# Moving the five stores of keys and values to a later place in the queue of SyncE

**Profile.** One profiled execution on the slowest core, in us unless ns is written; L12 is line 12 of the kernel. 1 busy time (PEld: TensorE's weight loads), 2 busy tenths in 40 slices (PEclk: granted clock), 3 DMA queues, 4 the chain that ended last, 5 costly groups with the idle time before them and its releaser, 6 DMA issues.

```text
span 1369.0 us, 27539 instructions
## 1 busy us (share of the span) xinstructions
PE 1244.9 (91%) x10264; PEld 868.0 (63%) x10264; DVE 1053.6 (77%) x2097; ACT 1052.0 (77%) x1886; POOL 614.5 (45%) x488
## 2 busy tenths in 40 slices
PE   7756899989999999999999999999999999988974
PEld 5322665658666776658666776658666776657863
DVE  4787459995889769985899669995899669994565
ACT  3444768888887978888887978888887877877655
POOL 0032025572455526562455526562455526462563
PEclk9967999999999999999999999999999999999997
DMA  7554423434254345433354335433354334431001
GB/s 246 156 88 108 91 49 72 93 70 98 53 119 80 71 78 93 102 71 93 71 108 79 77 71 93 102 70 93 72 107 78 81 75 78 78 52 42 32 1 62
DMA packets 323156, 114.81 MB, mean 84 GB/s; under 512 B 302416, under 2 KB 309456, under 8 KB 320848
## 3 DMA queue, kind: packets, MB, share of 16 engines
q1 hardware_dynamic: 323024, 113.06, 39.2%
HBM read 26.66 MB, written 18.87 MB: 33 GB/s over the span
## 4 chain that ended last, share of the span: by engine, by line
PE 60%; ACT 15%; DVE 11%; issue 6%; DMA 3%; POOL 2%; SPq 1%; ACTq 0%; DVEq 0%; POOLq 0%
PE ps L387 19%; PE ps L402 11%; PE ps L286 11%; PE ps L335 7%; ACT spent L776 4%; PE ps L414 3%; PE ps L304 2%; PE ps L422 2%; ACT z L850 2%; DMA x2T<-xr 2%; ACT z L858 2%; DVE xr L1827 2%; DVE z L1939 1%; DVE z L1927 1%; ACT xoT L815 1%
## 5 line engine op out<-in xcount | busy, mean ns | idle before, releaser
L2851 POOL TENSOR_TENSOR h<-z,h 128x512 f16<-128x512 f32 x186 | 234.6, 1271 | 385.5 <-DVE h L1918 385.5
L387 PE MATMUL ps<-x2T,W 128*128 128x256 f16 x3072 | 351.1, 273 | 6.6 <-ACT Y L837 4.0
L387 PEld LDWEIGHTS ps<-x2T,W 128*128 128x128 f16 x3072 | 297.4, 98 | 56.9 <-issue 8.8
L402 PE MATMUL ps<-h,W 128*128 128x256 f16 x2232 | 273.0, 280 | 6.4 <-POOL h L2851 6.2
L402 PEld LDWEIGHTS ps<-h,W 128*128 128x128 f16 x2232 | 221.7, 101 | 54.5 <-issue 13.7
L2844 POOL TENSOR_TENSOR prob<-prob,rc 128x512 f32<-128x512 f32 x128 | 140.1, 1117 | 104.2 <-DVE rc L1863 104.2
L335 PE MATMUL ps<-WO,xoT 128*128 128x512 f16 x768 | 180.1, 385 | 5.0 <-DVE xoT L1874 5.0
L286 PE MATMUL ps<-xoT,WQ 128*128 128x512 f16 x768 | 174.3, 380 | 0.7 <-issue 0.5
L1827 DVE TENSOR_TENSOR xr<-ps,xr 128x512 f16<-128x512 f32 x128 | 87.8, 686 | 82.9 <-ACT xr L764 82.6
L2860 POOL TENSOR_TENSOR z<-Y,coup 128x512 f32<-128x512 f32 x62 | 100.2, 1616 | 83.5 <-ACT coup L885 69.7
L850 ACT ACTIVATE z<-z,b_col 128x256 f32<-128x256 f32 x248 | 113.2, 500 | 30.7 <-DVE z L1939 30.6
(11 more groups left out here) (159 smaller groups left out, 2064.2 us busy)
## 6 DMA issues: line engine op xcount, KB each, us to landing
xin<-x SPq DMA_DIRECT2D x16, 1024.0 KB, 5.5
out<-ot SPq DMA_DIRECT2D x64, 256.0 KB, 2.5
factor_rows<-coup SPq DMA_DIRECT2D x186, 0.5 KB, 2.1
pT<-pr SPq DMA_TRANSPOSE x128, 3.2
wq_s<-wq SPq DMA_DIRECT2D x1, 1024.0 KB, 5.9
wk_s<-wk SPq DMA_DIRECT2D x1, 1024.0 KB, 10.4
ctx_s<-ctxT SPq DMA_DIRECT2D x4, 256.0 KB, 10.3
wv_s<-wvT SPq DMA_DIRECT2D x1, 1024.0 KB, 10.9
```

The lines of the kernel that those rows point to most:

```text
L387: mm = e.matmul(ps[:, BANK_F[L], at * LBLK:(at + 1) * LBLK], w, v, start=(n == 0), stop=(n == 3 * C - 1))
L402: mm = e.matmul(ps[:, BANK_F[L], m * LBLK:(m + 1) * LBLK], w, v, start=(c + m + a == 0), stop=(c == C - 1 and m == C2 - 1 and a == 2))
L2851: e.tensor_tensor(h1[L][:, LO, pair(n)], z[L][:, pair(n)], h1[L][:, HI, pair(n)], ALU.subtract).then_inc(lg[L]["lo1"], 1)
```

**Starting point.**

| what | value |
|---|---|
| median of 3 runs | 1371.53 us (1369.87 to 1373.86) |
| the profiled execution's own time | 1371.05 us |
| its span in the trace | 1369.0 us |
| TensorE busy | 1244.9 us (91%) |
| VectorE busy | 1053.6 us (77%) |
| ScalarE busy | 1052.0 us (77%) |
| stretch 58 to 76 us: TensorE busy, granted clock, DMA share | 4.08 of 18 us, 0.67, 0.79 |
| stretch 76 to 104 us: VectorE busy, TensorE's granted clock | 26.71 of 28 us, 0.74 |
| stretch 104 to 128 us: DMA share | 0.59 |
| stretch 200 to 1369 us: TensorE busy | 1094.84 of 1169 us |

**Reference program.**

```python
# x: (8, 1024, 512), ctx_1024: (8, 64, 512), 16 heads of 32
q = layernorm(x)
qh = phase_sync(split_heads(q @ Wq.T + bq))
kh = phase_sync(split_heads(ctx @ Wk.T + bk))
vh = split_heads(ctx @ Wv.T + bv)
attn = softmax(einsum('bhqd,bhkd->bhqk', qh, kh) / sqrt(32))
x = x + merge_heads(einsum('bhqk,bhkd->bhqd', attn, vh)) @ Wo.T + bo
y = layernorm(x)
gf = global_net(y.mean(axis=1, keepdims=True))
out = y
for _ in range(3):
    tf = coupling_net(out)
    coupling = 0.1 + adaptive_range * (0.7 * gf + 0.3 * tf - 0.5) * 2.0
    out = out + coupling * twist(out)
return x + out
```

**Patch.** The call that issues the five stores moves, in SyncE's order, from behind the first transpose of the second block of batch 0 to behind the last transpose of the probabilities of batch 0. Nothing else is touched.

```diff
             kv_load(0)
             x_turn(0, 0, 1, 0)
-            kv_store(0)
             x_turn(0, 0, 1, 1); x_turn(0, 0, 1, 2); x_turn(0, 0, 1, 3)
             load_late(0, 4)
             p_turn(0, 0, 0); p_turn(0, 1, 0); p_turn(0, 0, 1); p_turn(0, 1, 1); p_turn(0, 2, 0); p_turn(0, 2, 1)
             p_turn(0, 3, 0); p_turn(0, 3, 1); p_turn(0, 4, 0); p_turn(0, 4, 1); p_turn(0, 5, 0); p_turn(0, 5, 1)
             p_turn(0, 6, 0); p_turn(0, 7, 0); p_turn(0, 6, 1); p_turn(0, 7, 1)
+            kv_store(0)
             load_next(0, 0)
             x_turn(0, 1, 0, 0); x_turn(0, 1, 0, 1); x_turn(0, 1, 0, 2); x_turn(0, 1, 0, 3)
             kv_load(1)
```

**Effect.** Run time stayed within half a per cent, down by 0.38%.

The changed kernel takes 1366.74 us (median of 14 runs, 1363.50 to 1369.85), the kernel before 1371.89 us (14 runs beside it, 1368.87 to 1376.20). The ratio is 0.9962 with a 95% interval of 0.9950 to 0.9975: 5.2 us less, between 3.4 and 6.9. Timed once more, on another occasion, the ratio was 0.9962 again (0.9941 to 0.9982).

What follows compares the result with a forecast made beforehand. The prediction took a chain through SyncE's order as the bound there, not TensorE or memory. A 6.3 us win less 0.5 us for traffic gave -5.8 us, 1365.7 us, with 8 chances in 10 for 1362.0 to 1369.5.

Steps and rivals of the forecast that it cites:

- The wait falls away, 6.3 us: Last tile of the second block, batch 0: ScalarE reaches it at 65.50 instead of 71.83 us, winning 6.3 us.
- Why the transpose was late: Second transpose of the second block: the five stores occupy SyncE from 60.09 to 66.20 us, so it is issued behind them.
- Issuing at the new place still fits: Between last transpose of probabilities and load of x: stores cost SyncE 6.1 us, against 9.95 us of slack after that load.
- The traffic at the new place, 0.5 us: Stores and load of x in flight beside last transpose of probabilities and first ones into x2T: 0.5 us taken off.
- Kept to the end, as TensorE has no other idle time: From batch 0's softmax to the kernel's end: the sum of -5.8 us stays, TensorE having no other idle time to lose it.
- The strongest way to a slower kernel: Stores' traffic delays four transposes into x2T by 2.3 us each: +2.9 us, 1374.4 us; slower by over 0.3% given 0.03.

**Why the prediction was right.**

The main cause of the 5.2 us: five stores stood in SyncE's order ahead of a transpose whose landing frees the buffer that ScalarE has to fill before the softmax of the first batch, and ScalarE idled 6.32 us for it. With the stores behind the last transposes of probabilities that wait is gone in both profiles of the changed kernel; ScalarE wrote the tile in question 6.30 and 5.43 us earlier, counted from the first transpose of the block.

- **The wait falls away, 6.3 us: the wait right, the size only once.** The prediction said that ScalarE would reach the tile when its normalization ends and win 6.3 us, and took it that the first transpose still releases ScalarE 3.2 us after its issue. In the first profile it did so after 3.4 us, and the tile came at 65.04 us, right behind the normalization at 65.01. In the second profile of the same kernel the first transpose, with the second one in flight beside it, took 5.4 us, and ScalarE won 5.43 us. Two other runs with these transposes back to back (one with extra matmuls, one with the load of x moved) wrote the tile 7.74 and 7.73 us after the first transpose, near the 7.67 of the second profile and not the 6.80 of the first.
- **Why the transpose was late: half right.** The prediction put all of the wait down to SyncE, busy for 6.1 us with issuing, and held that the memory did not bind there. With 2 MB stored at the old place and only 1.0 us of issuing the transpose was issued 5.1 us earlier but landed only 9.2 us after its issue, and ScalarE still waited 4.96 us. With SyncE held up as long but no store in flight it waited 4.46 us. The transpose was kept back twice over, by its issue and by the stores' bytes ahead of it in the queue, and the two mostly overlap; since the change takes both away, the wait fell away though the reason given was too narrow. None of these runs, nor the one with the values' stores alone put back (4.08 us of waiting), had a time clear of the kernel before: ratios of 0.9976, 0.9992 and 0.9991.
- **Issuing at the new place still fits: right.** The stores took SyncE the same 6.1 us there, and 3.9 us of slack stayed ahead of the next transpose.
- **The traffic at the new place, 0.5 us: too much.** The prediction took it off for the stores and the load of x in flight beside the transposes. One transpose took 4.9 us instead of 3.1 and held ScalarE for 1.94 us. It went away when the load of x alone was moved behind the transposes, and the second half then started no earlier. From the second group of matmuls of the output projection to the start of the second half, the stretch that holds this traffic, the kernel before took 29.40 us and the changed one 29.60 and 29.42.
- **"Kept to the end, as TensorE has no other idle time": the reason wrong, the outcome not settled.** TensorE was idle for more than half of the stretches in question. By the first matmul of the second half 4.1 us of the 6.3 were left in one profile (140.22 against 144.79 us, less the 0.49 us by which the first transpose was earlier already), and 3.6 us of 5.4 in the other. In the first pair of traces the loss falls into two groups of 12 matmuls that ran 3.49 and 4.23 us before and 4.30 and 5.28 after, at a granted clock of 0.78 and 0.63 before and of 0.62 and 0.50 after; 0.50 is the lower of its two levels (1.2 GHz). That the clock is the reason is read from the traces, not shown by a run: with extra matmuls in the gaps the second of the two groups ran in 2.75 us, but the second half started no earlier, because TensorE then waited for transposes. Nor is it shown that the change made these groups slow. In the three runs that kept 4.1 to 5.0 us of the wait they were as slow (4.05 to 4.72 and 5.28 us), and from the last tile to the second half these took 74.2 to 75.7 us, the changed kernel 75.18 and 74.76, and the one trace of the kernel before 72.96.
- **The strongest way to a slower kernel**, four transposes late by 2.3 us each, did not come: in the first profile one of the four was late, by 1.8 us, off the path.

The forecast of 5.8 us less came near the measured 5.2 in part by luck: the 0.5 us were taken off for traffic that cost the start of the second half at most 0.2 us, while the win at the tile was 0.9 us smaller in three of four traces, for a reason that the prediction didn't have.

What stays open is the difference between the 3.6 to 4.1 us at that point of the traces and the 5.2 us of the medians. The interval, 3.4 to 6.9 us, holds both. If the one trace of the kernel before was quicker there than its other executions, the win at the tile was kept nearly whole; one trace can't show that.

**What to carry to other kernels.**

Stores that nobody waits for soon should stand behind the short transfers that an engine waits for, not ahead of them in the same queue; look for an engine's idle time ended by a transfer that was itself issued late or landed late. Ask both when it was issued and how long it took to land: where the two causes overlap, taking away one alone wins little (1.4 and 1.9 us here against 5.4 to 6.3 for both).

**What the runs showed of the hardware.**

Two transposes issued back to back, with no other DMA beside them, weren't always as quick as a lone one: in three of four profiles with that order the first took about 5.4 us from its issue to ScalarE, in the fourth 3.4, and with the second one held back 3.2. That the second one slows the first is not shown: in the run in which SyncE only waited at the old place, the next two were issued 1.4 us apart as well, and landed in 3.3 and 3.2 us. For ScalarE's last tile that made 0.87 us between two executions of the same kernel.

The four stores of values cost SyncE 5.54 us of issuing behind the 1 MB store of keys and 3.93 us without it, while that store itself, with rows of 8 KB, took 0.52 us to issue. At the new place it was the same, 5.47 us behind the store of keys and 3.96 without it. The length of issuing depended on what was issued just before.
